# Node stage of an equivariant graph layer: VectorE's products in 20 larger instructions, one TensorE visit for the linear terms, two scalar units on GpSimd

## The chip, the cores and the metric

One core of a Trainium2 chip runs the whole program. The metric is the device time of one execution in microseconds (us); lower is better. Three executions of the kernel before are shown; their median is 6470.67 us.

## The reference, cut to what matters

There are 50,000 nodes with 160 features each: 64 scalars and 32 vectors of three components. A layer norm and a ReLU give `h`; a message is formed for each of 50,000 edges and summed at its target node. The change touches only what follows, the node update, which combines a node's features (`xs`, `xv`) with the sum of its messages (`a0`, `a1`):

```python
u0 = einsum('nu,nv,uvw->nw', xs, a0, Wu_ss) * INV64 + einsum('nui,nvi,uvw->nw', xv, a1, Wu_vv) * (INV_SQRT3 * INV32)
u1 = einsum('nu,nvi,uvw->nwi', xs, a1, Wu_sv) * INV_SQRT2048 + einsum('nui,nv,uvw->nwi', xv, a0, Wu_vs) * INV_SQRT2048
u0 = u0 + xs @ Lu_s * INV8
u1 = u1 + einsum('nui,uw->nwi', xv, Lu_v) * INV_SQRT32
return node_features + concatenate([u0, u1.reshape(n, 96)], axis=-1)
```

All of it is float32.

## The kernel before, in words

The program runs in two stages, one after the other. `edges` makes the messages and scatters their sums into `agg` in HBM. `nodes` then walks over 100 tiles of T = 500 nodes. The change is in `nodes`, but for the loading and scaling of the linear weights in `setup`.

In `nodes` the features lie on the partitions and the 500 nodes of a tile along the free dimension. An outer product of two feature sets is cut into **chunks**: a chunk is one VectorE (DVE) multiplication at L1033 of a factor held in PSUM, repeated along the free dimension, by a factor in SBUF. TensorE (PE) then contracts the product with weights and adds it up in the PSUM banks U0 (scalar outputs) and U1 (vector outputs). `chunks` is a list of 32 per tile, made from the string ORDER:

- `vv`: 4 sets of three chunks, one for each component, 2 x 500 elements each, written to VP. GpSimd (POOL) adds the three components in two additions (L921, L924, `add_components`), and PE contracts the sum.
- `sv` and `vs`: 8 pairs, 3 x 500 elements each, written to one of the three buffers P. Their PSUM factor is not a copy but the result of PE's `sources` (L1077): two matmuls of 64 rows, side by side in the array, into two banks.
- `ss`: 4 chunks of 4, 2, 2 and 2 units (a unit is 500 elements), written to P. The other 22 units are made by POOL, two at a time, into three buffers G (`products`, L914).

PSUM factors of `vv` and `ss` chunks are copied by ScalarE (ACT) in `fill` (L974). The four banks `ring[0..3]` are taken in turn, so chunk n needs chunk n - 4 to be done. Every engine writes its order out by hand and waits on counting semaphores: `made` counts DVE's chunks, `taken` the P buffers that PE has read, `made_g` and `taken_g` the same for G, `added_v` and `taken_v` for the vector sums, `copied` and `source_ready` the filled banks.

PE's order (`body` under `block.tensor`) is set by the chunk loop: for each chunk that is not `vv` it waits for `made` and contracts P. G_AFTER and V_AFTER say after which chunk a G or a vector sum is contracted. Contractions use 32 of the array's 128 columns, and four of them run side by side; a `sv` or `vs` contraction has only three (one for each component), and the RIDERS, three of the four vector sums, use the fourth column group there, a quarter at a time (`ride`, L1139). At the head of a tile PE runs `sources` for chunks 3 and 4, the linear term of the scalars (`lin_s`, L1106), after chunk 0 `back` of the tile before (L1151, L1152, back to node-major), after a G the linear term of the vectors (`lin_v`, under L1101), and after chunk 8 `turn_sums` for the next tile (L1067, L1069). ACT copies U0 and U1 out at the end of a tile (L999, L1001); `lin_s` waits for the first of these copies, `lin_v` for the second. DVE's `finish` (L1047) adds the result to X after chunk 4.

SyncE's queue (SP) loads and stores everything, in one order written out in `load_rotated` and `body`; its loads wait for the buffers that they fill.

Of the kernel before, what the change touches and what calls it, by code (L numbers as in the profile page):

```python
# [5 lines left out]
F32 = mybir.dt.float32  # L6
# [10 lines left out]
T = R * SUB  # L17
# [17 lines left out]
SS_SIZES = (4, 2, 2, 2)  # L35
# [7 lines left out]
def program(nc, x, src, dst, attr, consts, weights, out):  # L43
# [23 lines left out]
    with ExitStack() as whole:  # L67
# [21 lines left out]


def setup(nc, ctx, agg, N, consts, weights, ident, edge_w, w_ss, w_vv, w_u, sum_w, lin_s, lin_v, back_s, back_v):

    lin_s_eye = ctx.enter_context(nc.sbuf_tensor("lin_s_eye", [128, 128], F32))
    lin_v_eye = ctx.enter_context(nc.sbuf_tensor("lin_v_eye", [128, V], F32))
# [9 lines left out]
             (lin_s[:, :], weights["lin_s"]), (lin_v[:, :], weights["lin_v"]),  # L104
             (lin_s_eye[:, :], consts["lin_s_eye"]), (lin_v_eye[:, :], consts["lin_v_eye"]),
# [30 lines left out]
    def scale_node_weights(dve):  # L136
        dve.wait_ge(loaded, 16 * len(loads))
        dve.scalar_tensor_tensor(out=lin_s[:, :], in0=lin_s[:, :], scalar=INV8, in1=lin_s_eye[:, :],
                                 op0=ALU.mult, op1=ALU.add)
        dve.scalar_tensor_tensor(out=lin_v[:, :], in0=lin_v[:, :], scalar=INV_SQRT32, in1=lin_v_eye[:, :],  # L140
                                 op0=ALU.mult, op1=ALU.add)
# [523 lines left out]
def nodes(nc, ctx, NT, x_t, agg_t, out_t, hs_rows, hv_rows, bs, bv, ident, w_ss, w_vv, w_u, sum_w, lin_s, lin_v,  # L665
# [14 lines left out]
    v_a = [sb(f"v_a{u}", [128, JV, C3, T]) for u in range(2)]  # L680
    v_b = [sb(f"v_b{u}", [128, C3, T]) for u in range(2)]
# [11 lines left out]
    NR = 4  # L693
    ring = [ctx.enter_context(nc.psum_tensor(f"ring{r}", [128, 512], F32)) for r in range(NR)]
# [14 lines left out]
    passed_sp = sem("node_loads_waits_passed")  # L709
    made = sem("made")  # L710
# [19 lines left out]
    def vv(k):  # L730
        return [("vv", k, c) for c in range(C3)]

    def sv(k):
        return [("sv", k, 0), ("vs", k, 0)]
# [11 lines left out]
    assert NCH % NR == 0  # L746
# [4 lines left out]
    NCP, NSP = c_before[NCH], NCH - c_before[NCH]  # L751
    last_vv = max(n for n, ch in enumerate(chunks) if ch[0] == "vv")
# [17 lines left out]
    RIDERS = ["v0", "v1", "v2"]  # L770
    after = {n: [("g", m) for m in range(NG) if G_AFTER[m] == n and f"g{m}" not in RIDERS]
             + [("v", m) for m in range(KV) if V_AFTER[m] == n and f"v{m}" not in RIDERS] for n in range(NCH)}
    rides = {}
    for start, name in sorted(((V_AFTER if name[0] == "v" else G_AFTER)[int(name[1:])], name) for name in RIDERS):
        free = [n for n in range(start, NCH) if chunks[n][0] in ("sv", "vs") and n not in rides][:4]
        assert len(free) == 4
        for i, n in enumerate(free):
            rides[n] = (name[0], int(name[1:]), i)
    for what in "gv":

        done = sorted([(n, m) for n in after for w, m in after[n] if w == what]
                      + [(n - 0.5, rides[n][1]) for n in rides if rides[n][0] == what and rides[n][2] == 3])
        assert [m for _, m in done] == list(range(NG if what == "g" else KV))
# [5 lines left out]
    TURN = 8  # L789
    DOUBLE = [21, 22, 23, 27, 29]  # L790
    TAKE_SUMS = 12
# [16 lines left out]
    def _(sp):  # L808
# [5 lines left out]
        def load_h(t, u):  # L814
            if not (isinstance(t, int) and t < 2):
                sp.wait_ge(u1_out, t - 1)
            for b in range(2):
                sp.dma_start(v_a[u][V * b:V * b + V, :, :, :].rearrange("p j c n -> p (j c n)"),
# [15 lines left out]
        def load_v(t, u):  # L834
# [4 lines left out]
            for b in range(4):  # L839
                sp.dma_start(v_b[u][V * b:V * b + V, :, :].rearrange("p c n -> p (c n)"),  # L840
# [6 lines left out]
        def load_s_more(t, u, k):  # L847
            if not is0(t):
                if k == KS_G:
# [52 lines left out]
    def _(pool):  # L902
# [15 lines left out]
        def add_components(t, k):  # L918
            vp = VP[k % 2]
            pool.wait_ge(made, t * NCH + vv_at[k] + 1)  # L920
            nc.gpsimd.tensor_tensor(vp[:, 0, :, :], vp[:, 0, :, :], vp[:, 1, :, :], ALU.add)\  # L921
                .then_inc(half_added, 1)
            pool.wait_ge(half_added, t * KV + k + 1)
# [14 lines left out]
    def _(act):  # L938
# [8 lines left out]
        def double(t, u, i):  # L947

            if i == 0:
                act.wait_ge(h_in[u], (t - u) * (H_LOADS // 2) + H_LOADS)  # L950
                to, frm = v_a[u][S:128, :, :, :], v_a[u][0:S, :, :, :]
# [5 lines left out]
        def fill(t, u, n):  # L957

            kind, k, c = chunks[n]
            if not (is0(t) and n < NR):  # L960
                act.wait_ge(made, t * NCH + n - NR + 1)
            if kind == "ss" and k == 0:
                act.wait_ge(s_in[u], (t - u) * 16 + 32)
                frm = s_b[u][:, :]
            elif kind == "ss":
                act.wait_ge(s_more_in[k - 1], t * 32 + 32)
                frm = s_more[:, k - 1, :]
            elif k == 0:
                act.wait_ge(v_in[u], (t - u) * 32 + 64)
                frm = v_b[u][:, c, :]  # L970
            else:
                act.wait_ge(v_more_in, t * 64 + 64)
                frm = v_more[:, k - 1, c, :]
            nc.scalar.activation(ring[n % NR][:, 0:T], frm, ACT.Copy).then_inc(copied, 1)  # L974

# [6 lines left out]
        def body(t, u, last):  # L982
            for n in range(3, NCH):
                if chunks[n][0] in ("vv", "ss"):
                    fill(t, u, n)
                if not last:
                    if n == TAKE_SUMS:
                        take_sums(t + 1)
                    if n in DOUBLE:
                        double(t + 1, 1 - u, DOUBLE.index(n))  # L990
# [15 lines left out]
    def _(dve):  # L1006
        def product(t, u, n):
# [3 lines left out]
            else:  # L1011
                dve.wait_ge(source_ready, t * NSP + n - c_before[n] + 1)
# [4 lines left out]
            if kind == "vv":  # L1017
                if c == 0 and not (is0(t) and k < 2):
                    dve.wait_ge(taken_v, t * KV + k - 1)
                out, b = VP[k % 2][:, c, :, :], v_a[u][:, :, c, :]  # L1020
            else:

                before_it = reuse[n]
                if before_it is not None and not (is0(t) and before_it < 0):
                    dve.wait_ge(taken, t * NPC + before_it + 1)  # L1025
                if kind == "ss":
                    size = ss_size[chunks[n]]
                    out, b = p[:, 0:size, :], s_a[u][:, c:c + size, :]
                elif kind == "sv":
                    out, b = p[:, 0:C3, :], v_b[u][:, :, :]  # L1030
                else:
                    out, b = p[:, 0:C3, :], v_a[u][:, 0, :, :]
            nc.vector.tensor_tensor(out, ring[n % NR][:, 0:T].unsqueeze(1).broadcast_to((128, out.shape[1], T)), b,  # L1033
                                    ALU.mult).then_inc(made, 1)

        reuse = []
        for n in range(NCH):
            m = p_before[n]  # L1040
            same = [q for q in range(-NPC, m) if (q + NPC if q < 0 else q) % NP == m % NP]
            reuse.append(max(same))
# [17 lines left out]
    def _(pe):  # L1060
# [221 lines left out]
```

## Time and profile before

| | us |
|---|---|
| runs | 6470.67, 6458.12, 6477.71 |
| the profiled execution's own time | 6471.93 |
| its span in the trace | 6469.8 |
| DVE busy over the span | 5806.0 (90%) |
| PE busy over the span | 5850.4 (90%) |
| POOL busy over the span | 5720.5 (88%) |
| ACT busy over the span | 2683.3 (41%) |

The page's 40 slices of the span show the two stages: DVE is at 7 tenths for the first 11 slices and at 9 from there on. "PEclk" is the clock that TensorE was granted, in tenths of full speed. DVE's recorded durations overlap a little from one instruction to the next, so what an instruction costs in a row of them is read from start to start.

### The profile page before, as it was taken

The page shows a single profiled execution, that of the slowest core. Times are in us where ns is not written, and L with a number is a line of the kernel's source. Part 1 is how long each engine was busy: PE and PEld are TensorE (multiplying, and loading weights), DVE is VectorE, ACT ScalarE, POOL GpSimd, SP SyncE. Part 2 cuts the span into 40 slices and gives each one's busy share as a digit, 9 for nine tenths or more (in the row PEclk, how much of TensorE's full clock was granted, in tenths as well). Part 3 has the DMA queues.
Part 4 walks back from the last instruction along what each step waited for, and adds up shares of the span by engine and source line. Part 5 has one row for each costly group of instructions (what it writes and reads, how often), then busy time and mean ns, then how long its engine had stood idle before and what let it go on. Part 6 is the DMA issues. An engine that isn't in the chain of part 4 may idle for free.

```text
span 6469.8 us, 126726 instructions
## 1 busy us (share of the span) xinstructions
PE 5850.4 (90%) x40600; PEld 2719.0 (42%) x40600; DVE 5806.0 (90%) x9628; ACT 2683.3 (41%) x4701; POOL 5720.5 (88%) x2729
## 2 busy tenths in 40 slices
PE   4888888888859999999999999999999999999998
PEld 3888888888812222222222222222222222222222
DVE  4777777777759999999999999999999999999999
ACT  3555555555523434333333333333333333333333
POOL 4777777777769999999999999999999999999998
PEclk7999999999979999999999999999999999999999
DMA  7545555544467777777777777777777777676764
GB/s 267 95 92 95 95 94 94 94 89 91 88 136 164 162 163 162 162 163 162 164 162 164 162 163 163 163 162 164 161 163 161 164 160 165 159 167 158 167 158 114
DMA packets 521543, 943.22 MB, mean 146 GB/s; under 512 B 232236, under 2 KB 395676, under 8 KB 505260
## 3 DMA queue, kind: packets, MB, share of 16 engines
q1 hardware_dynamic: 319388, 844.07, 56.7%
q0 software_dynamic: 202000, 97.69, 9.0%
q14 instruction: 132, 1.08, 0.0%
q8 instruction: 23, 0.38, 0.0%
HBM read 745.65 MB, written 194.52 MB: 145 GB/s over the span
## 4 chain that ended last, share of the span: by engine, by line
DVE 34%; PE 24%; issue 10%; ACT 1%; DVEq 1%; DMA 0%; SPq 0%; ACTq 0%
DVE P L1033 27%; DVE VP L1033 8%; PE U L1117 7%; PE U L1101 7%; PE ring L1077 3%; PE prep L1151 2%; PE U L1106 1%; PE U L1139 1%; PE prep L1152 1%; PE prep L1067 1%; ACT ring L974 1%; PE prep L1069 1%; DVEq L1025 0%; ACT st L945 0%; DMA v_more<-sum_vectors 0%
## 5 line engine op out<-in xcount | busy, mean ns | idle before, releaser
L914 POOL TENSOR_TENSOR G<-s_a,s_more 128x1000 f32<-128x1000 f32 x1100 | 2540.4, 2340 | 34.8 <-DMA s_more<-sum_scalars 34.8
L1101 PE MATMUL U<-P,sum_w 128*32 128x500 f32 x9600 | 1605.0, 588 | 213.7 <-DVE P L1033 213.7
L1033 DVE TENSOR_TENSOR VP<-ring,v_a 128x1000 f32<-128x1000 f32 x1200 | 1361.0, 1190 | 59.9 <-ACT ring L974 59.9
L1033 DVE TENSOR_TENSOR P<-ring,v_b 128x1500 f32<-128x1500 f32 x800 | 1369.2, 1711 | 47.1 <-PE U L1101 47.1
L1033 DVE TENSOR_TENSOR P<-ring,v_a 128x1500 f32<-128x1500 f32 x800 | 1368.1, 1710 | 0.0
L1139 PE MATMUL U<-VP,w_vv 128*32 128x500 f32 x2400 | 1214.6, 588 | 0.0
L1117 PE MATMUL U<-G,w_ss 128*32 128x500 f32 x8800 | 1201.2, 589 | 0.0
L974 ACT ACTIVATE ring<-v_more 128x500 f32<-128x500 f32 x900 | 532.8, 592 | 1500.6 <-DVE P L1033 1490.0
L921 POOL TENSOR_TENSOR VP<-VP 128x1000 f32<-128x1000 f32 x400 | 932.8, 2332 | 190.5 <-DVE VP L1033 190.3
L357 POOL DMA_INDIRECT agg<-total,to_i x400 | 815.4, 2039 | 292.9 <-DMA agg<-total,to_i 159.1
L924 POOL TENSOR_TENSOR VP<-VP 128x1000 f32<-128x1000 f32 x400 | 938.3, 2346 | 31.4
L1077 PE MATMUL ring<-s_a,w_u 64*128 64x500 f32 x1600 | 882.8, 632 | 53.6 <-DVE VP L1033 21.5
L1077 PE MATMUL ring<-s_b,w_u 64*128 64x500 f32 x1600 | 882.8, 632 | 0.0
L1101 PEld LDWEIGHTS U<-P,sum_w 128*32 128x32 f32 x9600 | 321.2, 108 | 1307.3 <-DVE P L1033 896.0
L643 PE MATMUL acc<-msg,same 125*125 125x164 f32 x3200 | 784.4, 400 | 0.9 <-ACT total L565 0.9
L643 PEld LDWEIGHTS acc<-msg,same 125*125 125x125 f32 x3200 | 752.8, 324 | 1.1 <-issue 1.1
L342 POOL DMA_INDIRECT xg<-x,dst_i x400 | 507.7, 1269 | 187.1 <-issue 124.1
L1033 DVE TENSOR_TENSOR P<-ring,s_a 128x1000 f32<-128x1000 f32 (+1 forms) x400 | 580.4, 1451 | 0.0
L1117 PE MATMUL U<-P,w_ss 128*32 128x500 f32 x4000 | 573.6, 585 | 0.2
L629 PE MATMUL lin<-edge_w,turned 128*125 128x256 f32 x800 | 299.9, 461 | 271.8 <-DVE msg L465 271.4
L1077 PEld LDWEIGHTS ring<-s_a,w_u 64*128 64x128 f32 x1600 | 235.7, 185 | 673.8 <-DVE VP L1033 467.7
L1117 PEld LDWEIGHTS U<-G,w_ss 128*32 128x32 f32 x8800 | 237.1, 109 | 664.6 <-issue 508.9
(81 smaller groups left out, 7189.7 us busy)
## 6 DMA issues: line engine op xcount, KB each, us to landing
v_more<-sum_vectors SPq DMA_DIRECT2D x400, 562.5 KB, 9.2
s_a<-h_scalars SPq DMA_DIRECT2D x100, 1000.0 KB, 11.6
v_a<-h_vectors SPq DMA_DIRECT2D x200, 375.0 KB, 6.5
v_b<-sum_vectors SPq DMA_DIRECT2D x400, 187.5 KB, 5.3
s_more<-sum_scalars SPq DMA_DIRECT2D x600, 125.0 KB, 2.7
sum_vectors<-st SPq DMA_DIRECT2D x600, 62.5 KB, 1.7
agg<-zeros POOLq DMA_DIRECT2D x25, 1262.5 KB, 40.9
xn<-x SPq DMA_DIRECT2D x100, 312.5 KB
```

Source lines behind the costliest of these rows:

```text
L342: pool.indirect_dma_start(xg[v][:, a, :], None, x, bass.IndirectOffsetOnAxis(ap=dst_i[v][:, a:a + 1], axis=0))\
L357: pool.indirect_dma_start(agg, bass.IndirectOffsetOnAxis(ap=to_i[u][:, a:a + 1], axis=0), total[u][:, a, 0:D], None, compute_op=ALU.add)\
L643: ins = nc.tensor.matmul(acc[0:R, a, 0:D + SUB], same[u][:, b, a:T:SUB], msg[u][:, b, :], start=(b == 0), stop=(b == SUB - 1))
L914: nc.gpsimd.tensor_tensor(G[g % NB][:, :, :], s_a[u][:, j0:j0 + JG, :], s_more[:, k - 1, :].unsqueeze(1).broadcast_to((128, JG, T)), ALU.m ...
L921: nc.gpsimd.tensor_tensor(vp[:, 0, :, :], vp[:, 0, :, :], vp[:, 1, :, :], ALU.add)\
L924: nc.gpsimd.tensor_tensor(vp[:, 0, :, :], vp[:, 0, :, :], vp[:, 2, :, :], ALU.add)\
L974: nc.scalar.activation(ring[n % NR][:, 0:T], frm, ACT.Copy).then_inc(copied, 1)
L1033: nc.vector.tensor_tensor(out, ring[n % NR][:, 0:T].unsqueeze(1).broadcast_to((128, out.shape[1], T)), b, ALU.mult).then_inc(made, 1)
L1077: nc.tensor.matmul(ring[(n + side) % NR][:, 0:T], w_u[S * side:S * side + S, 128 * k:128 * k + 128], frm, start=True, stop=True).then_inc( ...
L1101: return nc.tensor.matmul(to, w, moving, start=start, stop=(at == stops[g] and end))
L1117: ins = nc.tensor.matmul(to, w[:, V * half:V * half + V], p[:, m, :], start=False, stop=(at == stops[m % 2] and m >= size - 2))
L1139: return nc.tensor.matmul(to, w[:, V * half:V * half + V], moving, start=(n == first_ride and not half), stop=(n == last_ride))
```

## The change

The chunks are made over: 20 per tile in four equal groups of five. A group holds a `vv` chunk of two components (4 units), a `vv` chunk of the third component (2 units), one `ss` chunk of 2 units, and two `svs` chunks of 6 units, each a `sv` and a `vs` product in one instruction. For that `v_b` and `v_a` become one tensor `v_ba`, P holds 6 units, and the ring is one tensor of four banks of which a chunk holds one or two (BANKS); FREED says how many chunks earlier the bank's former user comes.

DVE makes 8 scalar units in place of 10; POOL makes 24 in place of 22 (12 instructions L914 in place of 11). For vector sets 2 and 3 POOL adds only components 0 and 1, and PE contracts the third component itself: set 2 after chunk 11, set 3 as a fourth rider. The riders fill the 16 quarter places of the eight `svs` chunks. The linear terms share one step: five matmuls of 64 rows, two from the lower and three from the upper half of the rows, behind a wait for both copies out of U0 and U1.

```diff
-SS_SIZES = (4, 2, 2, 2)
+SS_SIZES = (2, 2, 2, 2)
...
-    P = [sb(f"P{r}", [128, max(SS_SIZES), T]) for r in range(NP)]
+    P = [sb(f"P{r}", [128, 2 * C3, T]) for r in range(NP)]
...
-    ORDER = "vsqsvqsqsvssqvss"
+    GROUP = 5
     chunks = []
-    for i, what in enumerate(ORDER):
-        n = ORDER[:i].count(what)
-        chunks += vv(n) if what == "v" else sv(n) if what == "s" else [ss[n]]
+    for i in range(KV):
+        chunks += [("vv", i, 0), ("vv", i, 2), ss[i], ("svs", 2 * i, 0), ("svs", 2 * i + 1, 0)]
+    BANKS = [(0, 2), (2, 3), (3, 4), (0, 2), (2, 4)]
+    FREED = [2, 2, 3, 3, 2]
...
-    order_g = ["g", "g", "v", "g", "g", "g", "v", "g", "g", "g", "v", "g", "g", "g", "v"]
+    order_g = ["g", "g", "v", "g", "g", "g", "v", "g", "g", "g", "v", "g", "g", "g", "v", "g"]
-    G_AFTER = [2, 4, 9, 10, 12, 17, 19, 20, 25, 27, 29]
-    V_AFTER = [7, 16, 23, 31]
+    G_AFTER = [1, 2, 4, 5, 7, 9, 10, 12, 13, 14, 16, 18]
+    V_AFTER = [3, 8, 13, 19]
+    TWO_PARTS = [2, 3]
+    W_AFTER = {2: 11, 3: 18}
-    RIDERS = ["v0", "v1", "v2"]
+    RIDERS = ["v0", "v1", "v2", "w3"]
-    TURN = 8
-    DOUBLE = [21, 22, 23, 27, 29]
-    TAKE_SUMS = 12
+    TURN = 6
+    DOUBLE = {13: [0], 14: [1, 2], 18: [3], 19: [4]}
+    TAKE_SUMS = 9
...
@@ add_components (POOL)
+            if k in TWO_PARTS:
+                nc.gpsimd.tensor_tensor(vp[:, 0, :, :], vp[:, 0, :, :], vp[:, 1, :, :], ALU.add)\
+                    .then_inc(added_v, 1)
+                return
...
@@ fill (ACT)
-            if not (is0(t) and n < NR):
-                act.wait_ge(made, t * NCH + n - NR + 1)
+            if not (is0(t) and n < 3):
+                act.wait_ge(made, t * NCH + n - FREED[n % GROUP] + 1)
...
@@ product (DVE)
+                    out, repeats = p.rearrange("p (q c) n -> p q c n", q=2), C3
+                    b = v_ba[u][:, 0:2, :, :]
+            first, end = BANKS[n % GROUP]
+            nc.vector.tensor_tensor(out, banks(n).unsqueeze(2).broadcast_to((128, end - first, repeats, T)), b,
                                     ALU.mult).then_inc(made, 1)
...
@@ sources (PE)
-            pe.wait_ge(made, t * NCH + n - NR + 2)
+            if not (is0(t) and n < 3):
+                pe.wait_ge(made, t * NCH + n - FREED[n % GROUP] + 1)
...
@@ accumulate (PE)
+            if kind == "lin":
+                for half in range(2):
+                    nc.tensor.matmul(U0[V * half:V * half + V, 0:T], lin[0:S, V * half:V * half + V],
+                                     s_a[u][0:S, 0, :], start=True, stop=False)
+                for c in range(C3):
+                    ins = nc.tensor.matmul(U1[V * c:V * c + V, 0:T], lin[S:128, 0:V], v_ba[u][S:128, 1, c, :],
                                            start=True, stop=False)
...
+                for side in range(2):
+                    for c in range(C3):
+                        ins = add(2 + c, sum_w[:, k, :], p[:, C3 * side + c, :], side == 1)
+                    if (at_chunk[at], side) in rides:
+                        ride(t, u, (at_chunk[at], side))
...
@@ body (PE)
             sources(t, u, 3)
             if not is0(t):
                 pe.wait_ge(u0_out, t)
-            accumulate(0, u, None)
+                pe.sem_inc(passed_pe, 1)
+                pe.wait_ge(u1_out, t)
+                pe.sem_inc(passed_pe, 1)
+            accumulate(t, 0, u, None)
             at = 1
+            sources(t, u, 4)
             for n in range(NCH):
-                if n == first_p:
-                    if not is0(t):
-                        pe.wait_ge(u1_out, t)
-                    accumulate(at, u, None)
-                    at += 1
-                if 0 < n < NCH - 3 and chunks[n + 3][0] == "sv":
+                if n and n % GROUP == 0:
                     sources(t, u, n + 3)
+                if n > GROUP and n % GROUP == 2:
+                    sources(t, u, n + 2)
```

In `setup` the two linear weight tensors and their two identity tensors become one of each, so two loads fewer are issued, once.

## Rows read from the trace of the kernel before

**Rows 1.** The page: span and busy time of each engine.
```profile
span 6469.8 us, 126726 instructions
PE 5850.4 (90%) x40600; PEld 2719.0 (42%) x40600; DVE 5806.0 (90%) x9628; ACT 2683.3 (41%) x4701; POOL 5720.5 (88%) x2729
```

**Rows 2.** Busy time, granted clock, DMA share and GB/s, node stage.
```profile
1930.00:6469.00 4539.00, 4289.18 (x32058) 1275.41 (x32050) 4483.02 (x3245) 1740.97 (x2449) 4308.55 (x1868) 1.00 0.71 161
```

**Rows 3.** Groups by shape, DVE, 3000 to 3900 us: busy, mean ns, idle before.
```profile
L1033 DVE TENSOR_TENSOR P<-ring,v_b 128x1500 f32<-128x1500 f32 x156 | 267.0, 1711 | 9.4 <-PE U L1101 9.4
L1033 DVE TENSOR_TENSOR VP<-ring,v_a 128x1000 f32<-128x1000 f32 x234 | 265.4, 1190 | 0.0
L1033 DVE TENSOR_TENSOR P<-ring,s_a 128x2000 f32<-128x2000 f32 x20 | 44.7, 2235 | 0.0
L1047 DVE TENSOR_TENSOR X<-X,prep 125x640 f32<-125x640 f32 x20 | 16.2, 812 | 0.0
```

**Rows 4.** Timeline of DVE over one tile: start us, duration us, instruction [idle before].
```profile
3233.27 3.40 DVE L1033 TENSOR_TENSOR VP<-ring,v_a 128x1000 f32<-128x1000 f32 x3
...
3239.84 0.81 DVE L1047 TENSOR_TENSOR X<-X,prep 125x640 f32<-125x640 f32 x1
3240.57 2.24 DVE L1033 TENSOR_TENSOR P<-ring,s_a 128x2000 f32<-128x2000 f32 x1
3243.28 1.72 DVE L1033 TENSOR_TENSOR P<-ring,v_b 128x1500 f32<-128x1500 f32 x1 [0.47 <-PE U L1101]
...
3279.34 3.40 DVE L1033 TENSOR_TENSOR VP<-ring,v_a 128x1000 f32<-128x1000 f32 x3
```

**Rows 5.** Timeline of PE: transposes, two visits for G, head of a tile.
```profile
3202.11 0.65 PE L1067 MATMUL prep<-ident,A 125*128 125x125 f32 x4
...
3203.11 0.68 PE L1077 MATMUL ring<-s_a,w_u 64*128 64x500 f32 x1
...
3204.15 1.88 PE L1117 MATMUL U<-G,w_ss 128*32 128x500 f32 x16
3205.85 1.02 PE L1117 MATMUL U<-P,w_ss 128*32 128x500 f32 x8
...
3233.41 0.62 PE L1101 MATMUL U<-P,sum_w 128*32 128x500 f32 x3 [0.53 <-DVE P L1033]
...
3235.22 0.68 PE L1077 MATMUL ring<-s_a,w_u 64*128 64x500 f32 x1
...
3236.26 1.04 PE L1106 MATMUL U<-s_a,lin_s 128*32 128x500 f32 x8
3237.23 0.54 PE L1151 MATMUL prep<-back_v,u 128*125 128x160 f32 x2
...
3239.34 1.04 PE L1117 MATMUL U<-G,w_ss 128*32 128x500 f32 x8
3240.20 1.01 PE L1101 MATMUL U<-v_a,lin_v 128*32 128x500 f32 x6
3241.14 0.68 PE L1077 MATMUL ring<-s_a,w_u 64*128 64x500 f32 x1
...
3242.18 1.46 PE L1101 MATMUL U<-P,sum_w 128*32 128x500 f32 x9
```

**Rows 6.** Timeline of ACT: the copies out of U0 and U1.
```profile
3235.36 0.59 ACT L999 ACTIVATE u<-U 128x500 f32<-128x500 f32 x1 [3.01 <-PE U L1117]
3235.85 0.58 ACT L1001 ACTIVATE u<-U 128x500 f32<-128x500 f32 x1
```

**Rows 7.** Timeline of POOL: one vector sum, then three products.
```profile
3203.95 2.34 POOL L921 TENSOR_TENSOR VP<-VP 128x1000 f32<-128x1000 f32 x1 [1.46 <-DVE VP L1033]
3206.38 2.34 POOL L924 TENSOR_TENSOR VP<-VP 128x1000 f32<-128x1000 f32 x1
3208.67 6.90 POOL L914 TENSOR_TENSOR G<-s_a,s_more 128x1000 f32<-128x1000 f32 x3
```

**Rows 8.** DMA issues, 3000 to 3900 us: KB each, median us to landing.
```profile
v_more<-sum_vectors SPq DMA_DIRECT2D x76, 562.5 KB, 8.7
```

More of the change, by code:

```diff
@@ L137, in scale_node_weights @@
         dve.wait_ge(loaded, 16 * len(loads))
[L138 to L141, printed above, removed]
+        for part, f in ((lin[0:S, :], INV8), (lin[S:128, :], INV_SQRT32)):
+            eye = lin_eye[0:S, :] if f == INV8 else lin_eye[S:128, :]
+            dve.scalar_tensor_tensor(out=part, in0=part, scalar=f, in1=eye, op0=ALU.mult, op1=ALU.add)
         dve.tensor_scalar(w_ss[:, :, :], w_ss[:, :, :], INV64, None, ALU.mult)
@@ L692, in nodes @@
     U1 = ctx.enter_context(nc.psum_tensor("U1", [128, 512], F32))
-    NR = 4
-    ring = [ctx.enter_context(nc.psum_tensor(f"ring{r}", [128, 512], F32)) for r in range(NR)]
+    ring = ctx.enter_context(nc.psum_tensor("ring", [128, 4, 512], F32))
     prep = ctx.enter_context(nc.psum_tensor("prep", [128, 2, 512], F32))
@@ L709, in nodes @@
     passed_sp = sem("node_loads_waits_passed")
+    passed_pe = sem("node_matmul_waits_passed")
     made = sem("made")
@@ L1019, in product @@
                     dve.wait_ge(taken_v, t * KV + k - 1)
-                out, b = VP[k % 2][:, c, :, :], v_a[u][:, :, c, :]
-            else:
-                before_it = reuse[n]
-                if before_it is not None and not (is0(t) and before_it < 0):
-                    dve.wait_ge(taken, t * NPC + before_it + 1)
+                end = min(c + 2, C3)
+                out, repeats = VP[k % 2][:, c:end, :, :], JV
+                b = v_ba[u][:, 1:1 + JV, c:end, :].rearrange("p j c n -> p c j n")
+            else:
+                if not (is0(t) and p_before[n] < NP):
+                    dve.wait_ge(taken, t * NPC + p_before[n] - NP + 1)
                 if kind == "ss":
                     size = ss_size[chunks[n]]
-                    out, b = p[:, 0:size, :], s_a[u][:, c:c + size, :]
-                elif kind == "sv":
-                    out, b = p[:, 0:C3, :], v_b[u][:, :, :]
-                else:
-                    out, b = p[:, 0:C3, :], v_a[u][:, 0, :, :]
-            nc.vector.tensor_tensor(out, ring[n % NR][:, 0:T].unsqueeze(1).broadcast_to((128, out.shape[1], T)), b,
+                    out, repeats = p[:, 0:size, :].unsqueeze(1), size
+                    b = s_a[u][:, c:c + size, :].unsqueeze(1)
+                else:
+                    out, repeats = p.rearrange("p (q c) n -> p q c n", q=2), C3
+                    b = v_ba[u][:, 0:2, :, :]
+            first, end = BANKS[n % GROUP]
+            nc.vector.tensor_tensor(out, banks(n).unsqueeze(2).broadcast_to((128, end - first, repeats, T)), b,
                                     ALU.mult).then_inc(made, 1)
[L1038 to L1042, printed above, removed]
         def finish(t, u):
@@ L1074, in sources @@
             k = chunks[n][1]
[L1075 removed]
+            if not (is0(t) and n < 3):
+                pe.wait_ge(made, t * NCH + n - FREED[n % GROUP] + 1)
+            first = BANKS[n % GROUP][0]
             for side, frm in enumerate((s_a[u][0:S, 0, :], s_b[u][S:2 * S, :])):
[L1077 to L1078 removed]
@@ L1080, in _ @@
-        first_p = min(n for n in range(NCH) if chunks[n][0] != "vv")
-        plan = [("lin_s", 0, 0)]
+                ins = nc.tensor.matmul(ring[:, first + side, 0:T], w_u[S * side:S * side + S, 128 * k:128 * k + 128],
+                                       frm, start=True, stop=True).then_inc(source_ready, 1)
+        plan = [("lin", 0, 0)]
+        at_chunk = {}
         for n in range(NCH):
-            if n == first_p:
-                plan.append(("lin_v", 0, 0))
             if chunks[n][0] != "vv":
+                at_chunk[len(plan)] = n
@@ L1136, in ride @@
             else:
-                w, moving = w_vv[:, j * KV + m, :], VP[m % 2][:, 0, j, :]
+                w, moving = w_vv[:, j * KV + m, :], VP[m % 2][:, 0 if what == "v" else 2, j, :]
             to = (U0 if half else U1)[C3 * V:C3 * V + V, 0:T]
-            return nc.tensor.matmul(to, w[:, V * half:V * half + V], moving, start=(n == first_ride and not half),
-                                    stop=(n == last_ride))
+            ins = nc.tensor.matmul(to, w[:, V * half:V * half + V], moving, start=(n == first_ride and not half),
+                                   stop=(n == last_ride))
+            if piece == 3 and what != "w":
+                ins.then_inc(taken_g if what == "g" else taken_v, 1)
         def back(t):
```

146 lines of the change are left out of this document (67 added, 79 removed).

## The prediction

> **What bounds the kernel now.** First the page: three engines are busy for about 90% of the span, so no share of busy time decides anything [rows 1]. Next the windows of the node stage, about 4600 us and all that the change touches: DVE works for 4483 of 4539 us (99%), POOL and PE for 95% and 94%, TensorE's granted clock is 1.00 (the 2.4 GHz level) [rows 2]. DVE bounds this stage. The timeline of DVE gives the period: 3279.34 - 3233.27 = 46.07 us a tile, for 100 tiles, with one wait, 0.47 us for a P buffer that PE has not yet read [rows 4]. That wait is early in the tile, and tells where PE is late: behind the tile's head.
>
> **The price of a DVE product.** 1000 columns take 1190 ns and 1500 take 1711 [rows 3]: 521 ns per unit of 500, and 148 ns that hold no columns. Of these, 83 ns lie over the neighbour: three records of 1190 ns fill only 3.40 us, and 812 ns cost 0.73 from start to start [rows 3, 4]. So from start to start 2 units cost 1.107 us, 3 cost 1.628, 4 cost 2.152. Per tile: 15 x 1.107 + 16 x 1.628 + 2.152 + 0.73 (finish) = 45.5, with the wait 46.0 of the 46.07. Six units stand in no row. Upwards the line gives 1.711 + 3 x 0.521 - 0.083 = 3.19; the other end is two products of three, 3.26, or more if the two-bank pattern costs something. The existing rows already repeat a bank two, three or four times at one rate, and finish reads two banks at 667 + 145 ns, the same fixed part [rows 3]. I take 3.19.
>
> **DVE after.** A group is 2.152 + 1.107 + 1.107 + 2 x 3.19 = 10.75. Four groups and finish: 43.72 us. Of the 1.8 us removed, 1.04 are the two scalar units given to POOL, the rest 12 fixed parts of 65 ns. With the old wait gone too, the gain would be 2.35 us a tile.
>
> **POOL after.** A product costs 6.90 / 3 = 2.30, a vector sum of two additions 3208.67 - 3203.95 = 4.72 [rows 7]. Before 11 x 2.30 + 4 x 4.72 = 44.2, after 12 x 2.30 + 2 x 4.72 + 2 x 2.3 = 41.6, so the unit pair moved here is more than paid for by two additions gone. Walking its order with time 0 at DVE's first product of a tile: set 0 is ready for POOL at 3.4 and summed at 8.1, before PE asks at about 11.8 (second quarter of chunk 3's contraction); set 1 at 19.9, asked at 21.9; set 2 at 29.2, asked at about 31; the last G at 41.5, asked at about 43. POOL is late nowhere.
>
> **PE after.** A visit (four column groups, two passes) costs (3205.85 - 3204.15) / 2 = 0.85; sources 1.04, and 0.1 for the change of shape; back 2.11; the transposes 1.00 [rows 5]. Before: 33 visits, 8 sources, two linear terms (0.97 and 0.94), back, transposes: 42.2 us. After: 34 visits (a G and set 2's third component more, a `ss` visit less; set 3's rides), one linear step: also 42.2. The linear step, five matmuls in two row halves, has no row. Its bounds are 0.83, as `lin_v` alone, and 1.91, both old steps. It is nearest to sources, which also put two row halves to work together: 1.04. By the page "TensorE: Matmul & The Clock Gate", section "Measured speedup vs the span model", in the Trainium skill, tiles that differ in rows and columns run at once, about 0.85 here; the sum would be 20 us lower by it.
>
> PE's total fits in 43.72. What matters is its order, since DVE now waits for sources that stand behind other work. I follow it from chunk 19's product, which ends at tile time 0 [rows 5, 6]:
> - 0.14 first contraction; chunk 19's two halves and set 3: 1.81 + 0.85 = 2.66, so 2.80.
> - sources(3), 1.04. The copies out of U0 and U1 end 3236.43 - 3235.22 = 1.21 after its start: the linear step, which now waits for both, starts at 4.05. This added wait holds all of PE's queue, 0.2 us.
> - linear step 1.04 and change 0.1: 5.2. sources(4): 6.24. back: 8.35. G, chunk 2, G: 10.9.
> - chunks 3 and 4, four halves: 14.3. G: 15.15. Change: 15.25.
> - sources(8): its second pass ends 1.10 later, and with 0.1 for the semaphore DVE can start chunk 8 at 16.45.
>
> DVE gets to chunk 8 at 4 x 1.107 + 2 x 2.152 + 2 x 3.19 + 0.73 = 15.84. So it waits 0.61 us, once a tile, in about the place where it waits 0.47 now. Afterwards PE catches up: sources(9) follows one G and the transposes at 18.25 and is ready at 19.45, against DVE at 19.65; then sources(13) and (18) are early by 0.5 us, (14) and (19) by more. Sources(3) and (4) are ready at 4.0 and 6.4, for 4.37 and 7.56.
>
> **ACT and the queues.** ACT makes 12 fills of PSUM factors in place of 16, four of them of two banks, at most 2 x 0.59 each [rows 6]. The tightest, chunk 1's, may start at 0 and is due at 2.15. ACT is busy for 38% [rows 2], and the copies for the next tile move within time in which it waits for DVE. The transposes end near 18, two us later than now, and the stores and loads that hang on them have until chunk 18 is done, at 40. The vector load behind chunk 16's copy (34.3) lands 8.7 us later [rows 8], at 43, due at 52. On SP's queue the three `s_more` loads wait for the same G's as before, and POOL's queue holds no DMA in this stage. The DMA share rises from 0.71 by 4%. All this costs nothing; if such a load came late, ACT's fill and then DVE would show it.
>
> **Sum.** 43.72 + 0.61 = 44.33 us a tile, 1.74 less, for 100 tiles 174 us. The edge stage is untouched, two loads in setup are hidden, the last tile's tail grows by one 0.85 visit. The profiled execution took 6471.9, 1.2 above the median: 6298 beside it, 6297 beside the median. The linear step's bounds move the wait to 0.4 or 1.48: 6277 to 6385.
>
> **The rivals.**
> - *No late source* (12%): the walk on PE overstates, for instance visits overlap more where shapes don't change. Then 43.72 a tile: 6471 - 235 = 6236. For it: margins of 0.6 us on a sum of fourteen terms. Against: the wait of 0.47 today, in the same stretch.
> - *PE late in several places* (20%): the linear step runs one half after the other, or the halves cost 0.1 more each with a wait between them. PE would need 43 to 44 and miss sources(9), (13), (18) too: a period of 44.8 to 45.5, 6345 to 6415. For it: the margins of 0.2 to 0.5.
> - *Riders run behind and not beside* (3%), the slower side. A rider now stands between two halves of the same chunk. Were its two passes no longer laid over the three others, each of 16 would cost 0.42: PE 42.2 + 6.7 = 48.9 a tile, 6470 + 280 = 6750. It turns slower from (46.2 - 42.5) / 16 = 0.23 a rider. Against: today's vector sums take the same place behind three matmuls, and PE's whole tile leaves no room for such a price in 46.07.
> - *GpSimd held up by DVE's longer products* (3%), slower too. POOL's 18 instructions may average 2.56 us before they pass 46.07; now it is 2.31. If each that meets a 6-unit product (58% of the time) waited for half of it, 18 x 0.58 x 1.6 = 16.8 us come on top: 58.4 a tile, 7700. Rows speak against: POOL's products follow each other at 2.30 while DVE is busy for 99% [rows 2, 7]. The Trainium skill's page "Perfetto Trace Analysis", section "Optimizing Scalar/DVE Operations", warns that moving work between these two may not help because they share an SBUF read port; by that rule the move of two units would bring nothing. The trace disagrees for these instructions.
>
> My forecast of one late source has 58%, own range 6262 to 6340. Some 4% are left for a mixture that ends in no change. A measurement tells 0.3%, some 19 us, from none. Faster by more: 58 + 12 + 20 = 90%; within: 4%; slower: 6%. The range takes in the first three cases but for the last 15 us of the third, and 8 us below the floor for the unknown price of six units: 6228 to 6400.
>
> **What would show it.** In the profile after: products of 3000 columns at 3274 ns (wrong if over 3350); a period of about 44.3 from one finish to the next; DVE idle only ahead of chunk 8, 0.6 us, released by PE's `ring` matmuls; the linear step at about 1.04 from start to start; POOL idle 2.7 us a tile, ahead of the sums of set 0 and set 3; no DMA as a releaser. The prediction is wrong if DVE waits in several chunks of a tile, or if POOL's instructions pass 2.5 us.

## The result and the profile after

The changed kernel took 6289.74 us (median of 4 runs, 6281.3 to 6301.39), the kernel before 6464.4 in the runs beside it: a ratio of 0.9732, 95% interval 0.9716 to 0.9749. That is 175 us less, where 174 were forecast; the forecast time was 6297. The profiled execution took 6301.39.

First the page of the changed kernel, span and busy times, and the windows of its node stage (busy us of each engine with the number of instructions, granted clock, DMA share, GB/s):

```profile
span 6299.3 us, 124983 instructions
PE 5759.1 (91%) x41800; PEld 2777.4 (44%) x41800; DVE 5628.6 (89%) x8428; ACT 2602.4 (41%) x4301; POOL 5483.4 (87%) x2629
```

```profile
1930.00:6299.00 4369.00, 4210.53 (x33380) 1331.84 (x33372) 4320.94 (x2073) 1670.23 (x2066) 4089.95 (x1776) 1.00 0.73 168
```

As in [rows 2] DVE is busy for 99% and the clock is 1.00. So the same engine bounds the stage, with fewer instructions.

The groups by shape, 3000 to 3900 us, against [rows 3] (busy us, mean ns, idle before), here DVE's products, POOL's products and the linear step:

```profile
L911 POOL TENSOR_TENSOR G<-s_a,s_more 128x1000 f32<-128x1000 f32 x246 | 569.8, 2348 | 0.0
L1036 DVE TENSOR_TENSOR P<-ring,v_ba 128x3000 f32<-128x3000 f32 x164 | 530.1, 3274 | 7.4 <-PE ring L1074 7.4
...
L1036 DVE TENSOR_TENSOR VP<-ring,v_ba 128x2000 f32<-128x2000 f32 x82 | 183.0, 2232 | 0.0
...
L1106 PE MATMUL U<-v_ba,lin 64*32 64x500 f32 x120 | 20.7, 590 | 0.0
L1103 PE MATMUL U<-s_a,lin 64*32 64x500 f32 x80 | 20.6, 584 | 4.7 <-ACT u L1003 4.7
```

Six units cost 3274 ns, the value drawn from the line through two and three units. The repeat over two PSUM banks costs nothing. POOL's instructions stay at 2.35 us beside DVE's longer products.

One tile on DVE (start us, duration us, instruction, idle before), against [rows 4]:

```profile
3206.89 0.81 DVE L1042 TENSOR_TENSOR X<-X,prep 125x640 f32<-125x640 f32 x1
...
3240.30 3.34 DVE L1036 TENSOR_TENSOR VP<-ring,v_ba 128x2000 f32<-128x2000 f32 x2
...
3251.04 0.81 DVE L1042 TENSOR_TENSOR X<-X,prep 125x640 f32<-125x640 f32 x1
...
3255.02 1.19 DVE L1036 TENSOR_TENSOR P<-ring,s_a 128x1000 f32<-128x1000 f32 x1
3256.58 6.47 DVE L1036 TENSOR_TENSOR P<-ring,v_ba 128x3000 f32<-128x3000 f32 x2 [0.37 <-PE ring L1074]
...
3267.33 6.46 DVE L1036 TENSOR_TENSOR P<-ring,v_ba 128x3000 f32<-128x3000 f32 x2
```

The period is 3251.04 - 3206.89 = 44.15 us, against 46.07. There is one wait, ahead of chunk 8 and released by PE's sources. From the end of the record before it is 0.37. From start to start it is 1.56 where 1.11 is usual, so it costs 0.45. The old wait has to be read in the same way: in [rows 4] the start of the product after it comes 3243.28 - 3240.57 = 2.71 after the start of the one before, which costs 2.15, so it cost 0.56 and not 0.47.

The head of that tile on PE, against [rows 5]; tile time 0 is 3240.30:

```profile
3240.44 0.62 PE L1098 MATMUL U<-P,sum_w 128*32 128x500 f32 x3 [0.39 <-DVE P L1036]
3240.46 0.61 PE L1146 MATMUL U<-VP,w_vv 128*32 128x500 f32 x1
...
3242.14 1.02 PE L1114 MATMUL U<-VP,w_vv 128*32 128x500 f32 x8
3243.09 0.68 PE L1074 MATMUL ring<-s_a,w_u 64*128 64x500 f32 x1
...
3244.43 0.61 PE L1103 MATMUL U<-s_a,lin 64*32 64x500 f32 x2 [0.24 <-ACT u L1003]
3244.45 0.62 PE L1106 MATMUL U<-v_ba,lin 64*32 64x500 f32 x3
...
3245.41 0.68 PE L1074 MATMUL ring<-s_a,w_u 64*128 64x500 f32 x1
...
3246.45 0.54 PE L1160 MATMUL prep<-back_v,u 128*125 128x160 f32 x2
...
3248.56 1.04 PE L1114 MATMUL U<-G,w_ss 128*32 128x500 f32 x8
...
3255.40 0.68 PE L1074 MATMUL ring<-s_a,w_u 64*128 64x500 f32 x1
...
3258.42 0.68 PE L1074 MATMUL ring<-s_a,w_u 64*128 64x500 f32 x1
...
3265.76 0.68 PE L1074 MATMUL ring<-s_a,w_u 64*128 64x500 f32 x1
```

The walk of the prediction can be laid beside it: sources(3) at 2.79 (2.80 forecast), linear step 4.13 (4.05), sources(4) 5.11 (5.2), back 6.15 (6.24), sources(8) 15.10 (15.25). In the linear step the matmuls of the two row halves start together, two and three of them. A rider (L1146) starts beside the three other matmuls of its pass, and the four passes up to 3242.14 take 1.70 us. The last two lines are sources(9) and sources(13). DVE started chunk 8 3256.58 - 3255.40 = 1.18 after its sources began; by that, sources(9) are ready at 3259.60 for a product at 3259.77, and sources(13) at 3266.94 for one at 3267.33. So the margins there are 0.17 and 0.39 us.

POOL waits where the two sums of that tile begin, for DVE:

```profile
3232.98 2.32 POOL L919 TENSOR_TENSOR VP<-VP 128x1000 f32<-128x1000 f32 x1 [0.99 <-DVE VP L1036]
...
3243.72 2.33 POOL L922 TENSOR_TENSOR VP<-VP 128x1000 f32<-128x1000 f32 x1 [1.55 <-DVE VP L1036]
```

Together 2.5 us of idle time a tile, ahead of sets 3 and 0.

**A step that does not fit.** The 99 periods between the first and the last tile, at 1.92 us each, would be 190 us, but the profiled executions differ by 170. The node stage alone, from DVE's first product at 1869.3 to the end, takes 4430.0 us; before, from 1850.2, it took 4619.6. That is 189.6 less. The other 19 us are in the edge stage, which the change does not touch. Run again is for that.

### The profile page after: what moved, and what is told of

It is laid out like the page before. It is cut to its first block, busy times and chain, and to the rows that moved or that the text cites. A ratio compares the mean times of both kernels' runs of the same rounds, so it can differ in the third digit from the quotient of the medians.

```text
span 6299.3 us, 124983 instructions
## 1 busy us (share of the span) xinstructions
PE 5759.1 (91%) x41800; PEld 2777.4 (44%) x41800; DVE 5628.6 (89%) x8428; ACT 2602.4 (41%) x4301; POOL 5483.4 (87%) x2629
## 4 chain that ended last, share of the span: by engine, by line
DVE 25%; PE 24%; issue 20%; ACT 1%; DVEq 1%; DMA 0%; SPq 0%; ACTq 0%
DVE P L1036 18%; PE U L1098 8%; PE U L1114 7%; DVE VP L1036 6%; PE ring L1074 3%; PE prep L1160 2%; PE U L1103 2%; PE prep L1161 1%; ACT u L1003 1%; DVEq L1027 0%; DMA v_more<-sum_vectors 0%; DVEq L1012 0%; DVEq L1014 0%; PE U L1146 0%; DMA A<-agg 0%
## 5 line engine op out<-in xcount | busy, mean ns | idle before, releaser
L911 POOL TENSOR_TENSOR G<-s_a,s_more 128x1000 f32<-128x1000 f32 x1200 | 2778.6, 2347 | 34.0 <-DMA s_more<-sum_scalars 34.0
L1036 DVE TENSOR_TENSOR P<-ring,v_ba 128x3000 f32<-128x3000 f32 x800 | 2586.0, 3274 | 36.9 <-PE ring L1074 36.9
L1098 PE MATMUL U<-P,sum_w 128*32 128x500 f32 x9600 | 1472.3, 585 | 129.9 <-DVE P L1036 121.0
L1146 PE MATMUL U<-VP,w_vv 128*32 128x500 f32 x3200 | 1462.5, 584 | 0.0
L1036 DVE TENSOR_TENSOR VP<-ring,v_ba 128x2000 f32<-128x2000 f32 (+1 forms) x800 | 1335.5, 1711 | 61.1 <-ACT ring L976 61.1
L976 ACT ACTIVATE ring<-v_more 128x1000 f32<-128x1000 f32 x600 | 480.1, 800 | 1252.3 <-DVE P L1036 1240.3
L922 POOL TENSOR_TENSOR VP<-VP 128x1000 f32<-128x1000 f32 x200 | 465.2, 2326 | 150.6 <-DVE VP L1036 150.6
L1114 PEld LDWEIGHTS U<-G,w_ss 128*32 128x32 f32 x9600 | 286.0, 109 | 676.6 <-issue 667.7
L919 POOL TENSOR_TENSOR VP<-VP 128x1000 f32<-128x1000 f32 x200 | 466.6, 2333 | 100.6 <-DVE VP L1036 100.6
L926 POOL TENSOR_TENSOR VP<-VP 128x1000 f32<-128x1000 f32 x200 | 464.4, 2322 | 15.7
L1036 DVE TENSOR_TENSOR P<-ring,s_a 128x1000 f32<-128x1000 f32 x400 | 476.0, 1190 | 0.0
L976 ACT ACTIVATE ring<-v_ba 128x1000 f32<-128x1000 f32 x200 | 160.0, 800 | 672.0 <-DVE P L1036 667.9
```

What stands on the lines that cost most here:

```text
L911: nc.gpsimd.tensor_tensor(G[g % NB][:, :, :], s_a[u][:, j0:j0 + JG, :], s_more[:, k - 1, :].unsqueeze(1).broadcast_to((128, JG, T)), ALU.m ...
L976: nc.scalar.activation(banks(n), frm, ACT.Copy).then_inc(copied, 1)
L1036: nc.vector.tensor_tensor(out, banks(n).unsqueeze(2).broadcast_to((128, end - first, repeats, T)), b, ALU.mult).then_inc(made, 1)
L1098: return nc.tensor.matmul(to, w, moving, start=False, stop=(at == stops[g] and end))
L1114: ins = nc.tensor.matmul(to, w[:, V * half:V * half + V], p[:, m, :], start=(at == first_u0 and m == 1), stop=(at == stops[m % 2] and m >= ...
L1146: ins = nc.tensor.matmul(to, w[:, V * half:V * half + V], moving, start=(n == first_ride and not half), stop=(n == last_ride))
```

## The experiments

Each ran five times or more beside the kernel before, except before_again, which ran once. Because the edge stage scatters, node stages and periods are compared, and the ratio is given beside.

**Again: the changed kernel as it is.** No edit.

> The changed kernel unaltered, to settle the edge stage. In the profiled execution of the changed kernel DVE's first node product started at 1869.3 us, in that of the kernel before at 1850.2, though the edge stage's code is the same; from there to the end the changed kernel takes 4430.0 and the kernel before 4619.6, 189.6 less. Theory A: the edge stage varies by some 20 us from run to run whatever the kernel; then this execution starts its first node product anywhere in 1845 to 1875, the rest takes 4430 +- 3, and the times scatter by about 20. Theory B: the change lengthens the edge stage by 19; then the first node product is at 1869 +- 3 again. Ratio to the kernel before by both: 0.970 to 0.975.

Measured: 6271.13 us median of 5 (6258.56 to 6301.44), ratio 0.9712 (0.9686 to 0.9737). The span of the profiled execution was 6269.0 us.

**Before_again: the kernel before as it is.** No edit, one execution.

> The kernel before unaltered, one look, for the start of its node stage. Executions of one kernel so far started their first node product at 1869 and 1839 us. Theory: the edge stage scatters by itself, so here it starts anywhere in 1835 to 1875, and the rest takes 4620 +- 3 as in the first profile. Rival: the kernel before has a node stage of another length each time.

Measured: 6457.23 us, span 6455.1. The first product's time is in the rows of the tile VP (duration min/median/max in ns, first and last start us), for the changed kernel, again, and before_again:

```profile
L1036 DVE TENSOR_TENSOR VP<-ring,v_ba x800: 1190/1711/2242, 1869.3 to 6278.3; 128x2000 f32<-128x2000 f32 x80, 128x1000 f32<-128x1000 f32 x80
```
```profile
L1036 DVE TENSOR_TENSOR VP<-ring,v_ba x800: 1189/1716/2246, 1839.2 to 6248.1; 128x2000 f32<-128x2000 f32 x80, 128x1000 f32<-128x1000 f32 x80
```
```profile
L1033 DVE TENSOR_TENSOR VP<-ring,v_a x1200: 1186/1189/1200, 1835.6 to 6435.9; 128x1000 f32<-128x1000 f32 x172
```

The node stages are 6269.0 - 1839.2 = 4429.8 and 6455.1 - 1835.6 = 4619.5, each within 0.2 of its first profile. The edge stage gave 1869 and 1839 for one kernel, 1850 and 1836 for the other. Theory B, 1869 +- 3 again, is out, and theory A holds, though 1839 lies a little below its 1845: the 19 us are scatter of a stage whose code is the same. What makes it scatter was not tried.

**Split: the joining of `sv` and `vs` undone on DVE alone.**

```diff
+            if kind == "svs":
+                for side in range(2):
+                    ins = nc.vector.tensor_tensor(
+                        p[:, C3 * side:C3 * side + C3, :],
+                        ring[:, first + side, 0:T].unsqueeze(1).broadcast_to((128, C3, T)),
+                        v_ba[u][:, side, :, :], ALU.mult)
+                ins.then_inc(made, 1)
+                return
```

> Changed kernel with each of the eight svs products (3000 columns) made by two DVE instructions of 1500, the second one reporting. Theory: the fixed part of 65 ns from start to start is all that the joining saves: DVE's work per tile rises by 8 x 0.065 = 0.52, and the wait ahead of chunk 8 falls by the 0.13 that chunks 3 and 4 take longer: period 44.15 + 0.39 = 44.54, 39 us above the changed kernel. Rival: the longer instructions run at a better or a worse rate, or free the ports for GpSimd; then the difference is over 60 or under 20 us.

Measured: 6310.08 us, ratio 0.9765 (0.9742 to 0.9788); node stage 6307.9 - 1839.2 = 4468.7, which is 38.7 above the changed kernel. Two finishes and the wait between them on the timeline:

```profile
3500.30 0.82 DVE L1050 TENSOR_TENSOR X<-X,prep 125x640 f32<-125x640 f32 x1
...
3505.72 6.60 DVE L1038 TENSOR_TENSOR P<-ring,v_ba 128x1500 f32<-128x1500 f32 x4 [0.24 <-PE ring L1082]
...
3544.84 0.82 DVE L1050 TENSOR_TENSOR X<-X,prep 125x640 f32<-125x640 f32 x1
```

The period is 44.54, as expected to the last digit. What joining saves is the fixed part of the instruction, 8 x 0.065 us, and a quarter of it was given back as a longer wait ahead of chunk 8: 0.37 in the changed kernel, 0.24 here.

**Lin_twice: a suspected cost doubled.**

```diff
-                for half in range(2):
...
+                for again in range(2):
+                    for half in range(2):
+                        nc.tensor.matmul(U0[V * half:V * half + V, 0:T], lin[0:S, V * half:V * half + V],
+                                         s_a[u][0:S, 0, :], start=True, stop=(again == 0))
+                    for c in range(C3):
+                        ins = nc.tensor.matmul(U1[V * c:V * c + V, 0:T], lin[S:128, 0:V],
+                                               v_ba[u][S:128, 1, c, :], start=True, stop=(again == 0))
```

> Changed kernel with the linear step issued twice; the second pass starts the sums anew, so the sums are the same. Theory: the chain from chunk 19's product through PE's head of tile to sources(8) sets DVE's wait one for one, so a second step (0.84 to 0.98 us) raises the wait from 0.45 to 1.3 or 1.4: period 45.0 to 45.15, 85 to 100 us above the changed kernel. Rival: PE has slack there and something else releases DVE: under 20 us above.

Measured: 6357.42 us, ratio 0.9849 (0.9828 to 0.9870); node stage 6355.3 - 1842.2 = 4513.1, 83 more. DVE's timeline, one tile:

```profile
3519.11 0.82 DVE L1042 TENSOR_TENSOR X<-X,prep 125x640 f32<-125x640 f32 x1
...
3525.50 6.47 DVE L1036 TENSOR_TENSOR P<-ring,v_ba 128x3000 f32<-128x3000 f32 x2 [1.21 <-PE ring L1074]
...
3564.10 0.82 DVE L1042 TENSOR_TENSOR X<-X,prep 125x640 f32<-125x640 f32 x1
```

The period is 44.99. The wait grew from 0.37 to 1.21 as the trace counts it, by 0.84, and the period by the same 0.84. So PE's head of tile sets DVE's wait one for one. The second linear step cost two passes of 0.42, the price of a visit of four column groups.

**Order: only PE's order changed, no work.**

```diff
-    G_AFTER = [1, 2, 4, 5, 7, 9, 10, 12, 13, 14, 16, 18]
+    G_AFTER = [1, 2, 5, 5, 7, 10, 10, 12, 13, 15, 16, 18]
...
-    TURN = 6
+    TURN = 7
```

> Changed kernel, but PE's order altered: each G contraction that stood just ahead of sources(8), (13) and (18) goes behind it (G_AFTER 4, 9, 14 become 5, 10, 15) and the transposes go from chunk 6 to after chunk 7. No work changes. Theory: the 0.45 us that DVE waits ahead of chunk 8 are PE's queue order, so sources(8) comes 0.84 sooner, the wait is gone and the period falls from 44.15 to 43.7: node stage 4387, time some 45 us below the changed kernel, about 6245. Rival: PE's total load sets the wait, so it returns before a later svs chunk and the time stays within 10 us of the changed kernel.

Measured: 6334.26 us, ratio 0.9814 (0.9787 to 0.9841); period 44.71, node stage 6319.9 - 1834.2 = 4485.7. That is 56 slower where 45 faster was expected: a miss. DVE's timeline and ACT's, same tile:

```profile
3239.63 6.47 DVE L1036 TENSOR_TENSOR P<-ring,v_ba 128x3000 f32<-128x3000 f32 x2
3247.03 3.35 DVE L1036 TENSOR_TENSOR VP<-ring,v_ba 128x2000 f32<-128x2000 f32 x2 [0.93 <-ACT ring L976]
```
```profile
3244.97 0.59 ACT L946 ACTIVATE st<-prep 128x500 f32<-128x500 f32 x1 [9.20 <-PE prep L1064]
3245.45 0.56 ACT L947 ACTIVATE st<-prep 32x500 f32<-32x500 f32 x1
3245.92 1.49 ACT L976 ACTIVATE ring<-v_more 128x1000 f32<-128x1000 f32 x2
```

The wait ahead of chunk 8 is gone, as expected. But the transposes now come later. ACT stands 9.2 us in front of its copy of them, and the fill for chunk 10 is queued behind that copy. It needed only the end of chunk 8's product, 3239.63 + 3.19 = 3242.82, and starts 3 us later. DVE waits 0.93 us from the end of the record before; from start to start it is 7.40 where 6.38 is usual, so it costs 1.02, which is the period's 44.71 - 43.69. The expectation had left out who waits behind the waiting instruction.

**Order2: ACT's copy moved behind the fill.**

```diff
-    TAKE_SUMS = 9
+    TAKE_SUMS = 10
```
The edit stands on top of order's.

> The kernel of run order, with ACT's copy of the turned sums (TAKE_SUMS) moved from ahead of the fill for chunk 10 to behind it. In run order the wait ahead of chunk 8 was gone, but DVE waited 0.93 us ahead of chunk 10 for ACT, whose queue was held by the transposes that came later. Theory: both waits are now gone, DVE is the only bound: period 43.72, node stage about 4388 against 4430 of the changed kernel, some 42 us less time. Rival: PE's load as a whole returns the wait at another svs chunk: period 44.1 or more.

Measured: 6220.43 us (6203.39 to 6265.37), ratio 0.9631 (0.9604 to 0.9659); node stage 6201.3 - 1816.7 = 4384.6, 45 below the changed kernel. Two finishes:

```profile
3534.61 0.81 DVE L1042 TENSOR_TENSOR X<-X,prep 125x640 f32<-125x640 f32 x1
...
3578.30 0.81 DVE L1042 TENSOR_TENSOR X<-X,prep 125x640 f32<-125x640 f32 x1
```
```profile
3000.00:3900.00 900.00, 877.92 (x6970) 280.78 (x6966) 900.00 (x435) 350.00 (x434) 854.34 (x372) 1.00 0.79 171
```

The period is 43.69, within 0.03 of the 43.72 that the prediction had as DVE's floor, and in the windows view (last line) DVE is busy for 900.00 of 900.00 us. The wait was queue order, not PE's load. This version beats both kernels.

**All_pool: both additions of all vector sets on POOL again.**

```diff
-    TWO_PARTS = [2, 3]
+    TWO_PARTS = []
...
-    RIDERS = ["v0", "v1", "v2", "w3"]
+    RIDERS = ["v0", "v1", "v2"]
```

> Changed kernel, but POOL makes both additions for all four vector sets again, as before the change; PE does one visit less, set 3's rider falls away. Theory: POOL then has 12 x 2.32 + 4 x 4.70 = 46.6 us a tile and becomes the bound: period 46.6 to 46.9, node stage 4670 to 4700, time over that of the kernel before by 0.8 to 1.3%. So the third components on PE are what pays for the two units on POOL. Rival: POOL has slack by its order, and the time stays within 30 us of the changed kernel.

Measured: 6490.18 us, ratio 1.0046 (1.0028 to 1.0064), slower than the kernel before. The node stage is 6472.3 - 1826.9 = 4645.4, the period 46.3. POOL's groups, 3000 to 3900 us, then one wait of PE and one of DVE:

```profile
L911 POOL TENSOR_TENSOR G<-s_a,s_more 128x1000 f32<-128x1000 f32 x233 | 538.4, 2343 | 0.0
L926 POOL TENSOR_TENSOR VP<-VP 128x1000 f32<-128x1000 f32 x78 | 182.0, 2334 | 6.1
L922 POOL TENSOR_TENSOR VP<-VP 128x1000 f32<-128x1000 f32 x78 | 181.8, 2331 | 0.0
```
```profile
3217.77 1.04 PE L1114 MATMUL U<-G,w_ss 128*32 128x500 f32 x8 [1.67 <-POOL G L911]
```
```profile
3222.52 6.47 DVE L1036 TENSOR_TENSOR P<-ring,v_ba 128x3000 f32<-128x3000 f32 x2 [0.80 <-PE ring L1074]
```

POOL waits for nothing but its own sum, and DVE waits for PE and PE for POOL. So POOL is the bound: with 12 products it cannot make both additions of all sets, and the third components on PE are what pays for the two units moved to it. The joined products with 11 products on POOL and all additions there were not tried; an estimate by the prediction's prices is 44.2 us a tile for POOL and 44.8 for DVE, so they need not bring a loss. The size was 0.5% and not 0.8 to 1.3, and the node stage lies below the 4670 to 4700 that was expected. With the prediction's own prices, 12 x 2.30 + 4 x 4.72 = 46.5, the period comes out within 0.2; the expectation had taken 2.32 and added a margin.

**Units: the two scalar units back on DVE.**

```diff
-SS_SIZES = (2, 2, 2, 2)
+SS_SIZES = (4, 2, 2, 2)
...
-    G_AFTER = [1, 2, 4, 5, 7, 9, 10, 12, 13, 14, 16, 18]
+    G_AFTER = [1, 4, 5, 7, 9, 10, 12, 13, 14, 16, 18]
```
The last "g" of POOL's order falls away.

> Changed kernel with the two scalar units given back to DVE (first ss chunk of 4 units, 11 products on POOL). Theory: DVE's work rises by 1.045 us to 44.77 a tile, and as that lies ahead of chunk 8 the wait of 0.45 there is gone; period 44.77, node stage 4490, 60 us above the changed kernel. So of the 1.92 us gained a tile these units bring 0.6 only. Rival: DVE's work and the wait add up, 45.2, 100 us above.

Measured: 6410.36 us, ratio 0.9912 (0.9887 to 0.9937); period 45.43, node stage 6431.3 - 1875.1 = 4556.2, so 126 above the changed kernel and not 60. POOL's, PE's and DVE's timelines:

```profile
3209.17 2.33 POOL L911 TENSOR_TENSOR G<-s_a,s_more 128x1000 f32<-128x1000 f32 x1 [2.97 <-PE U L1114]
3211.46 2.32 POOL L922 TENSOR_TENSOR VP<-VP 128x1000 f32<-128x1000 f32 x1
3213.86 2.35 POOL L926 TENSOR_TENSOR VP<-VP 128x1000 f32<-128x1000 f32 x1
```
```profile
3216.27 0.61 PE L1146 MATMUL U<-VP,w_vv 128*32 128x500 f32 x1 [0.51 <-POOL VP L926]
```
```profile
3221.76 6.47 DVE L1036 TENSOR_TENSOR P<-ring,v_ba 128x3000 f32<-128x3000 f32 x2 [0.60 <-PE ring L1074]
```

The edit had moved every G but the first one place later. POOL stood 3 us for a G buffer, its sum of set 1 came late, the rider held PE's queue, and the sources behind it came late for chunk 13. The run did not price the units, but it showed that chain.

**Units2: units, with `G_AFTER = [1, 2, 5, 5, 7, 9, 10, 12, 13, 14, 16]`.**

> Run units again with another placement of the 11 G contractions (after chunks 1, 2, 5, 5, 7, 9, 10, 12, 13, 14, 16). In run units POOL waited 5 us a tile for a G buffer that PE read later, its sum of set 1 came late, the rider held PE, and sources(13) came late: period 45.44 where 44.77 was expected. Here no G is read later than POOL needs its buffer, and two visits for the four-unit chunk ahead of sources(8) are paid by the G moved behind it. Theory: only DVE's 1.045 us stay: no wait, period 44.75, node stage about 4490, some 60 us above the changed kernel's 4430. Rival: giving units back costs more in itself (PE's two visits, SP's waiting load): period over 45.0.

Measured: 6374.92 us, ratio 0.9895 (0.9870 to 0.9919); node stage 6361.3 - 1822.7 = 4538.6, period 45.24. Again a miss: one wait is left, now ahead of chunk 9, since the visits that no longer stand ahead of sources(8) stand ahead of sources(9).

```profile
3519.69 3.28 DVE L1036 TENSOR_TENSOR P<-ring,v_ba 128x3000 f32<-128x3000 f32 x1 [0.42 <-PE ring L1074]
```

From start to start this product comes 0.50 late, and 44.74 + 0.50 is the period. So here too DVE's own price of the two units was about 1.05 us, and the rest is a place in PE's queue.

**Units3: the same, on top of order2** (SS_SIZES and POOL's order as in units, order2's G_AFTER without its last entry).

> Run order2 (PE's sources and ACT's copies in an order in which DVE never waits, period 43.69) with the two scalar units given back to DVE, the last of POOL's 12 products dropped. In run units2 the units cost 1.045 us on DVE as expected, but a wait of 0.42 came up ahead of chunk 9, since the extra visits stood ahead of sources(9). Theory: in this order nothing waits and the price of the two units is DVE's alone: period 44.74, node stage 4490, 105 us above run order2. Rival: the units carry a price of their own beyond DVE's work: period over 45.0.

Measured: 6328.28 us, ratio 0.9802 (0.9781 to 0.9824); node stage 6320.1 - 1832.5 = 4487.6, no wait on DVE. Finishes:

```profile
3501.35 0.95 DVE L1042 TENSOR_TENSOR X<-X,prep 125x640 f32<-125x640 f32 x1
...
3590.80 0.95 DVE L1042 TENSOR_TENSOR X<-X,prep 125x640 f32<-125x640 f32 x1
```

These are two periods apart, so the period is 44.725, 1.03 us above order2's 43.69, where 1.045 was expected. In an order without waits the two units cost what DVE works on them and nothing else.

## Why the prediction was right, point by point

- **DVE bounds the stage, before and after.** Right: 99% busy in both. In order2, where nothing waits for it, the period is DVE's sum to 0.03 us.
- **The price of six units**, 3.19 us from start to start. Right: 3274 ns recorded, two of them in 6.46.
- **DVE's saving of 1.8 us a tile.** Right, and its parts were measured: 1.03 for the two units (units3 against order2), 0.52 for the eight joins (split: 0.39 in the period and about 0.13 in a shorter wait). The 0.26 of the joined `vv` chunks was not tried alone. The period fell by 1.92, since the wait fell too, from 0.56 to 0.45; the prediction took the old wait at 0.47, from the end of a record.
- **POOL has room since two additions leave it.** Right in its order, with 2.5 us idle a tile, ahead of sets 3 and 0, where 2.7 was foreseen. All_pool shows that the condition is needed.
- **The late source ahead of chunk 8.** Right in place and cause, too large in size: 0.45 us where 0.61 was forecast. The linear step with its change of shape took 0.98, not 1.04 + 0.1, though it started 0.08 later than in the walk. Lin_twice shows why: five matmuls in two row halves cost two passes of 0.42, as a full visit does. The page "TensorE: Matmul & The Clock Gate", section "Measured speedup vs the span model", in the Trainium skill, says that tiles which differ in rows and columns run at once. The trace agrees, and the nearest row by shape, the sources, was not the nearest by cost. The rest of the 0.15 by which sources(8) came earlier is visits of 0.84 taken as 0.85.
- **One late source and no more.** Right by a small margin: 0.17 us at chunk 9 and 0.39 at chunk 13, where the walk had 0.2 and 0.5. Units and units2 each made a wait at one of these chunks by moving a few visits. The wait in order came another way, through ACT's queue.
- **The total.** The period was forecast 0.18 us too long (0.16 of the wait, 0.03 of DVE's sum), which made the forecast gain 16 to 18 us too small: the node stage fell by 189.6, not 174. The profiled executions differ by 170, as the edge stage took 19 us longer in this one. That the medians differ by 175 is partly luck. The scatter of the edge stage was not in the working.
- **The rivals.** "No late source" was not the case, but its floor exists and order2 reaches it. "PE late in several places" did not occur. Riders run beside: rider and three others take 0.42 a pass in the new order too. GpSimd is not held up: a product takes 2348 ns against 2341 before, beside products twice as long. The Trainium skill's page "Perfetto Trace Analysis", section "Optimizing Scalar/DVE Operations", warns that work moved between DVE and GpSimd might not help. Here it helped, by 1.03 us a tile on DVE for one more POOL instruction (units3 against order2).
- **Not foreseen, without cost:** the `s_more` loads took 5.8 us to land in place of 2.7, with no wait that came from them once the stage had started.

## What to carry to other kernels

Where one engine is busy for 99% of a stage, its work from start to start, summed over a period, is a floor; here a reordering reached it to 0.03 us. What lay above it was a place in another engine's queue, and a walk along that queue from the period's last product found it to 0.2 us. Before an instruction that waits is moved, look at what is queued behind it: a later transpose held a copy, the copy held a fill, and a gain of 45 us became a loss of 56. Work taken off the bound engine pays only while the engine that takes it stays below the new period: here POOL had to give up two additions for it.

## What the runs showed of the hardware that was not expected

- The edge stage, with the same code, ended at 1816.7 to 1875.1 us by the first node product over twelve profiled executions, while the node stage of an unaltered kernel came out within 0.2 us twice. Differences below 1% of this program are to be read from the node stage.
- In the profile of units3 the recorded duration of DVE's products grows during the node stage: six units take 3277 ns at its start and 3408 from 3000 to 3900 us (the lines below, mean ns), and the other products and the finish grow by as much. The period is still the sum of the usual costs from start to start. No other profile shows this, and its cause is open. So what an instruction costs is better read from one start to the next than from its record.

```profile
L1036 DVE TENSOR_TENSOR P<-ring,v_ba 128x3000 f32<-128x3000 f32 x12 | 39.0, 3277 | 0.4 <-PE ring L1074 0.4
```
```profile
L1036 DVE TENSOR_TENSOR P<-ring,v_ba 128x3000 f32<-128x3000 f32 x161 | 531.2, 3408 | 0.0
```
